# A relational graph layer: ring of eight turns, earlier indices, and selection matrices made with tensor_tensor

## The edit

The ring of the first stage gets eight turns in place of four. The first indices (now four turns' worth) are loaded by SyncE's queue as its first transfer, in place of ScalarE's. `dst_rows` moves to the space of the basis, so its load now waits until the relation matrices are made. The eight probe gathers at the end of GpSimd's second stage go.

`match` makes the four selection matrices of a group with one tensor_tensor (is_equal) over 128 x 512 elements, and `weigh` multiplies them with the weights in a second one, in place of four tensor_scalars that did both. `select_pair` makes both matrices of a pair with one tensor_tensor over 128 x 1024 elements in place of two tensor_scalars.

```diff
-RING = 4
+RING = 8
 RING_AT = 2 * ROW
-ROWS_AT = RING_AT + RING * DIRECT_PER_TURN * F
+RING_END = RING_AT + RING * DIRECT_PER_TURN * F
-HEAD = 8 * DIRECT_PER_TURN
+HEAD = 4 * DIRECT_PER_TURN
...
+ROWS_AT = UNIT
...
         def _(sp):
+            sp.dma_start(direct_src[:, 0:HEAD], src_cols[:, 0:HEAD]).then_inc(s_direct_head, 16)
             sp.dma_start(basis_sb, basis2).then_inc(s_basis, 16)
...
-            sp.dma_start(dst_rows, dst_flat[0:GP * GJ * GE].rearrange("(p n) -> p n", p=GP)).then_inc(s_rows, 16)
...
+            sp.wait_ge(w_product, 1)
+            sp.dma_start(dst_rows, dst_flat[0:GP * GJ * GE].rearrange("(p n) -> p n", p=GP)).then_inc(s_rows, 16)
...
-                for j, rows in enumerate(PROBES):
-                    pool.indirect_dma_start(
-                        out=gathered_rows[0:rows, j, :], out_offset=None, in_=x_rows,
-                        in_offset=bass.IndirectOffsetOnAxis(ap=direct_src[0:rows, j:j + 1], axis=0),
-                    ).then_inc(probed, 16)
-                pool.wait_ge(probed, 16 * len(PROBES))
...
-            act.dma_start(direct_src[:, 0:HEAD], src_cols[:, 0:HEAD]).then_inc(s_direct_head, 16)
...
+            def match(n, s):
+
+                edges = dst_key[:, bass.ds((FIRST_GROUP + n) * GROUP, GROUP)]
+                nc.vector.tensor_tensor(select[:, s, :, :],
+                                        node_iota[:, 0:WINDOW].unsqueeze(1).broadcast_to([P, GROUP, WINDOW]),
+                                        edges.unsqueeze(2).broadcast_to([P, GROUP, WINDOW]),
+                                        ALU.is_equal).then_inc(select_matched, 1)
+
+            def weigh(n, s):
+
+                dve.wait_ge(select_matched, n + 1)
+                edges = weight[:, bass.ds((FIRST_GROUP + n) * GROUP, GROUP)]
+                nc.vector.tensor_tensor(select[:, s, :, :], select[:, s, :, :],
+                                        edges.unsqueeze(2).broadcast_to([P, GROUP, WINDOW]),
+                                        ALU.mult).then_inc(select_ready, 1)
...
-            def select_pair(n, q, j):
-                last = nc.vector.tensor_scalar(pair_select[:, q % 2, j, :], key_iota[:, :],
-                                               direct_key[:, bass.ds(n * PAIR + j, 1)], None, ALU.is_equal)
-                if j == PAIR - 1:
-                    last.then_inc(pair_selected, 1)
+            def select_pair(n, q):
+                edges = direct_key[:, bass.ds(n * PAIR, PAIR)]
+                nc.vector.tensor_tensor(pair_select[:, q % 2, :, :],
+                                        key_iota[:, :].unsqueeze(1).broadcast_to([P, PAIR, KEYS]),
+                                        edges.unsqueeze(2).broadcast_to([P, PAIR, KEYS]),
+                                        ALU.is_equal).then_inc(pair_selected, 1)
...
                         add(0)
-                        select_pair(n, q, 0)
+                        select_pair(n, q)
                         add(1)
-                        select_pair(n, q, 1)
+                        match(n + 1, (q + 1) % 2)
                         add(2)
                         remainder(n, q)
-                        selection(g + 1, (q + 1) % 2)
+                        weigh(n + 1, (q + 1) % 2)
```

More of the change, by code:

```diff
@@ L77 @@
 RES_NODES = NODES_PADDED // RES_CHUNKS
-assert DIRECT_TILES % GROUP == 0 and TURNS % RING == 1 and RES_NODES * RES_CHUNKS == NODES_PADDED
+assert DIRECT_TILES % GROUP == 0 and RES_NODES * RES_CHUNKS == NODES_PADDED
 assert 0 <= GROUPS - FIRST_GROUP - TURNS * QUADS < QUADS
@@ L87 @@
 H_COLUMNS = max(WIDE_WINDOWS * WIDE, N_NODES + WINDOW)
-PROBES = (127, 126, 124, 120, 112, 64, 32, 16)
-ZEROES = [(c, min(c + ZERO_COLUMNS, end)) for begin, end in ((0, RING_AT), (ROWS_AT, H_COLUMNS))
+ZEROES = [(c, min(c + ZERO_COLUMNS, end)) for begin, end in ((0, RING_AT), (RING_END, H_COLUMNS))
           for c in range(begin, end, ZERO_COLUMNS)]
-RING_ZEROES = [(c, min(c + ZERO_COLUMNS, ROWS_AT)) for c in range(RING_AT, ROWS_AT, ZERO_COLUMNS)]
+RING_ZEROES = [(c, min(c + ZERO_COLUMNS, RING_END)) for c in range(RING_AT, RING_END, ZERO_COLUMNS)]
 def stores_due():
@@ L108 @@
 LAST_EDGES = N_EDGES - (GROUPS - 1) * GE
+ROWS_AT = UNIT
+assert ROWS_AT + GJ * GE <= ROW
 BN_STEPS = 10
@@ L153, in gnn_program @@
         dst_i = y_stage[:, TILE_COLUMNS:2 * TILE_COLUMNS].bitcast(i32)
-        direct_rows = h_arena[:, RING_AT:ROWS_AT].rearrange(
+        direct_rows = h_arena[:, RING_AT:RING_END].rearrange(
             "p (s k f) -> p s k f", s=RING, k=DIRECT_PER_TURN)
@@ L281, in gnn_program @@
         group_gathered = [sem(f"group_gathered_{s}") for s in range(RING_GROUPS)]
-        probed = sem("probed")
         select_ready = sem("select_ready")
+        select_matched = sem("select_matched")
         window_summed = sem("window_summed")
@@ L970, in narrow_tail @@
                     g = first + n
-                    if g + 1 < GROUPS:
+                    if g + 1 < GROUPS and first > 0:
+                        match(n + 1, (n + 1) % 2)
+                        weigh(n + 1, (n + 1) % 2)
+                    elif g + 1 < GROUPS:
                         selection(g + 1, (n + 1) % 2)
@@ L980, in _ @@
                 dve.sem_inc(turns_added, 1)
-                selection(FIRST_GROUP, 0)
+                match(0, 0)
+                weigh(0, 0)
                 def both(i):
@@ L988, in both @@
                         n = QUADS * i + q
-                        g = FIRST_GROUP + n
                         adds = q >= 2 and not first
```

## The program it belongs to

```python
W = jnp.einsum('rb,bio->rio', comp, basis)
msg = node_feats[src] * norm
s = jax.ops.segment_sum(msg, etype * N + dst, num_segments=R * N).reshape(R, N, -1)
h = jax.nn.relu(jnp.einsum('rni,rio->no', s, W) + bias)
res = jax.nn.relu(node_feats @ res_w.T + res_b)
y = h + res
mean, var = jnp.mean(y, axis=0), jnp.var(y, axis=0)
z = (y - mean) * jax.lax.rsqrt(var + BN_EPS) * gamma + beta
out = _layernorm(x + z, axis=-1)
```

## Where the time went without the edit

| | before |
|---|---|
| median of 3 runs | 2170.77 us (2164.12 to 2171.86) |
| profiled execution: time, span | 2169.91 us, 2168.1 us |
| GpSimd (POOL) busy | 1581.9 us, 73% |
| TensorE (PE) busy | 1463.0 us, 67% |
| VectorE (DVE) busy | 1232.3 us, 57% |
| ScalarE (ACT) busy | 674.4 us, 31% |
| chain that ended last, by engine | POOL 51%, DMA 21%, issue 16%, DVE 5%, PE 4% |
| L910, selection matrix 128x128 f32, x1044 | 291.3 us busy, 351 ns each |
| L445, the eight probes, x8 | 9.5 us busy, 1184 ns each |

### Profiler output for the unedited kernel

The page is one execution under the profiler, slowest core; times in us unless marked ns, Lnnn a source line. Parts: engine busy times, 40 slices in busy tenths (PEclk is TensorE's granted clock), DMA queues, the critical chain, the costliest instruction groups (busy, mean ns, idle before and its releaser), DMA issues.

```text
span 2168.1 us, 41796 instructions
## 1 busy us (share of the span) xinstructions
PE 1463.0 (67%) x12063; PEld 1040.5 (48%) x12112; DVE 1232.3 (57%) x3936; ACT 674.4 (31%) x1118; POOL 1581.9 (73%) x1605
## 2 busy tenths in 40 slices
PE   5898999899850575576656666666666656666728
PEld 3333333333320465565655555555656555555627
DVE  6766566666640465556555656555565556555664
ACT  4333443333320233323233333233332333323332
POOL 6667676776767777777777777777777777777771
PEclk8999999999985688978899979988797899889769
DMA  9999999999992211111111111111111111111101
GB/s 335 353 406 390 400 399 398 396 398 399 394 347 52 46 38 39 37 39 38 37 39 38 39 37 38 38 37 38 38 39 37 38 38 38 38 37 37 35 9 59
DMA packets 158122, 308.26 MB, mean 142 GB/s; under 512 B 38199, under 2 KB 71982, under 8 KB 157757
## 3 DMA queue, kind: packets, MB, share of 16 engines
q1 hardware_dynamic: 96849, 238.62, 28.6%
q0 software_dynamic: 50400, 51.49, 12.0%
q10 hardware_dynamic: 10842, 17.84, 2.2%
HBM read 82.02 MB, written 225.77 MB: 142 GB/s over the span
## 4 chain that ended last, share of the span: by engine, by line
POOL 51%; DMA 21%; issue 16%; DVE 5%; PE 4%; SPq 2%; ACTq 1%; ACT 0%; DVEq 0%; POOLq 0%
POOL w_high L440 48%; DMA message_table<-y_stage 20%; POOL h_arena L402 2%; DVE y_stage L869 2%; PE psum L621 2%; SPq L349 1%; DMA row_index<-src_cols 1%; DVE y_stage L1102 1%; PE psum L492 1%; PE psum L491 1%; PE psum L493 1%; POOL gathered_rows L445 0%; DVE xT L1088 0%; DMA x_direct<-h_arena 0%; ACT y_stage L671 0%
## 5 line engine op out<-in xcount | busy, mean ns | idle before, releaser
L440 POOL DMA_INDIRECT w_high<-message_table,row_index x1043 | 1041.6, 999 | 318.0 <-issue 318.0
L516 PE MATMUL psum<-y_stage,w_high 128*64 128x128 f32 x2086 | 348.5, 322 | 567.7 <-DMA w_high<-message_table,row_index 482.1
L402 POOL DMA_INDIRECT h_arena<-x_rows,direct_src x520 | 499.6, 961 | 205.1 <-issue 151.3
L516 PEld LDWEIGHTS psum<-y_stage,w_high 128*64 128x64 f32 x2086 | 277.7, 162 | 646.5 <-issue 368.5
L735 ACT COPY y_stage<-psum 128x512 f32<-128x512 f32 x260 | 268.7, 1033 | 309.4 <-PE psum L555 309.4
L869 DVE COPY y_stage<-psum 128x1024 f32<-128x1024 f32 x196 | 239.7, 1224 | 193.5 <-DMA message_table<-y_stage 159.8
L910 DVE TENSOR_SCALAR y_stage<-node_iota,dst_key,weight 128x128 f32<-128x128 f32 x1044 | 291.3, 351 | 80.2 <-ACT h_arena L661 80.2
L541 PE MATMUL psum<-y_stage 128*64 128x256 bf16 x3120 | 318.4, 310 | 4.7 <-issue 3.3
L671 ACT COPY y_stage<-psum 128x1024 f32<-128x1024 f32 x196 | 198.1, 1012 | 385.8 <-DMA message_table<-y_stage 267.5
L491 PE MATMUL psum<-w_lowhigh,x_hl 128*128 128x512 bf16 x735 | 280.5, 382 | 53.1 <-DVE y_stage L869 28.9
L492 PE MATMUL psum<-w_mid,x_hm 128*128 128x512 bf16 x784 | 298.7, 381 | 22.8 <-DVE x_hl L851 17.6
(11 more groups left out here) (87 smaller groups left out, 833.3 us busy)
## 6 DMA issues: line engine op xcount, KB each, us to landing
message_table<-y_stage SPq DMA_DIRECT2D x392, 512.0 KB, 10.7
w_high<-message_table,row_index POOLq DMA_INDIRECT x1043, 2.5
x_direct<-h_arena ACTq DMA_DIRECT2D x65, 256.0 KB, 7.1
y_stage<-x_direct SPq DMA_DIRECT2D x260, 64.0 KB
h_arena<-x_rows,direct_src POOLq DMA_INDIRECT x520
xT<-x2T SPq DMA_DIRECT2D x1, 6144.0 KB, 30.0
out<-y_stage SPq DMA_DIRECT2D x12, 256.0 KB, 2.0
h_arena<-basis SPq DMA_DIRECT2D x1, 2048.0 KB, 8.5
```

The lines of the kernel that those rows point to most:

```text
L402: pool.indirect_dma_start(out=direct_rows[:, s, k, :], out_offset=None, in_=x_rows, in_offset=bass.IndirectOffsetOnAxis(ap=direct_src[:, t ...
L440: pool.indirect_dma_start(out=ring_rows[0:rows, slot * GROUP + k, :], out_offset=None, in_=table, in_offset=bass.IndirectOffsetOnAxis(ap=r ...
L516: last = nc.tensor.matmul(psum[0:F, q * BANK:q * BANK + WINDOW], ring_rows[0:rows, slot * GROUP + k, :], select[0:rows, q % 2, k, :], star ...
```

## On the chip

Change in run time: +8.6%.

The changed kernel takes 2355.94 us (median of 4 runs, 2355.12 to 2357.9) against 2170.55 us beside it: a ratio of 1.0862 (95% interval 1.0839 to 1.0884), 185 us slower. The direction was forecast; the size lies outside the range of 2120 to 2310 us.

What follows compares the result with a forecast made beforehand. The prediction took GpSimd to bound the kernel end to end: 2171 us, minus 46 (ring, indices, tail), plus 115 (155 for gathers held up by tensor_tensors, less 40 for replaced tensor_scalars), gave 2240 us, between 2120 and 2310.

Steps and rivals of the forecast that it cites:

- GpSimd's gathers bound the kernel: Whole kernel: GpSimd's 520 gathers of x rows, then 1043 table gathers, one behind the other, bound it from end to end.
- a tensor_tensor holds a gather up: Table gathers: one meeting a VectorE tensor_tensor waits for its end, taking 1.65 or 2.13 us.
- what the tensor_tensors cost: Second stage: chance meetings cost 0.70 us a group, taken as 0.6; plus 155 us over 260 groups, less 40 for replaced tensor_scalars.
- The two rows that the prediction built on: Profile rows of gathers beside tensor_tensors of 1.22 and 1.78 us, both ending about 0.8 us behind VectorE's instruction.
- the ring: First stage: the longer ring cuts 47.0 us of waits for its stores, giving 40 us.
- the indices: First stage's start: 6.8 us of waiting for the first indices shrinks, giving 4 us.
- the tail: End of GpSimd's second stage: dropping the eight probes gives 2 us.
- The rival, that only tensor_scalar's fast form blocks: Table gathers fall to 950 ns, the time to about 2075 us; chance given for faster 0.24.

## Afterwards

### Why the time rose by more than forecast

**That GpSimd's gathers bound the kernel: right.** The 1043 table gathers wait for nothing but their own issue, before and after; the spans differ by 186.2 us, the gathers' busy time by 222.0 us one way and the first stage by 36.7 us the other.

**That a tensor_tensor holds a gather up: right, and the main cause.** VectorE's new tensor_tensors, two inputs from SBUF each, stop GpSimd's gathers until they end. Between 800 and 2004 us 191 gathers met the longest of them, which makes the pair's matrices, and 145 the one that multiplies by the weights. The mean table gather went from 999 to 1211 ns over 1043 gathers, 222 us. With all selection matrices made by tensor_scalar again, the rest of the change in place, it was 996 ns and the kernel took 2132.39 us. With one input of the longest tensor_tensor read from PSUM, at an unchanged 1.22 us (and a small matmul of each turn left out to free the bank), it was 1065 ns and 2201.38 us. The Trainium skill, SBUF — State Buffer, "Who interferes with whom", says that a VectorE instruction with two SBUF inputs contends with a GpSimd instruction that reads SBUF, its second input coming through a shared read interface. The 155 us that went with the second SBUF input agree; the same section's inference that tensor_tensor leaves descriptor generation alone doesn't carry over to these indirect gathers, which took up to 3.69 us in place of 0.945.

**The step that failed: what the tensor_tensors cost.** The prediction took each meeting as chance, its length and no more: 0.70 us a group, lowered to 0.6, or 155 us. The measured term is larger. The time of the table gathers above 945 ns is 1043 x (1211 - 945) = 277 us; at most 56 us of that was there before, and the prediction took 40 of those as replaced, so the new instructions cost about 277 - 16 = 261 us, 1.0 us a group.

What was missing is that a waiting gather can be passed over by VectorE's next instructions. Of the 191 gathers that met the pair's tensor_tensor, 48 waited behind the two next instructions as well, 1.64 us on average (78.8 / 48), where the other 143 waited 0.53 (75.5 / 143), the very mean that the prediction gives a chance meeting (1.07 / 2). Of the 145 that met the multiplication by the weights, 50 waited for the subtraction behind it too, 0.57 us in place of 0.24. Those extra waits are 48 x 1.11 + 50 x 0.33 = 70 of the 212 us over in that stretch of 200 groups: 0.35 us a group, an estimated 91 us over 260 groups. Without them 142 us are left, 0.71 us a group (6 us of it behind the other, short instructions), next to the 0.70 that the prediction worked out. It then took 0.6, because phases aren't random, which was 26 us the wrong way. The two together are about the 106 us between 155 and 261.

The phases indeed aren't random. VectorE's add waits for TensorE's sum (485.1 us in all), and TensorE for the gathered rows (573.2 us), which ties VectorE's work to the landing of a group's gathers. In the kernel after this came out near chance all the same (336 meetings in 200 groups, 347 by the prediction's reckoning), but it decides what a small delay of VectorE does. When VectorE waited for its own last instruction before it made the group's matrices and before the first subtraction, the kernel took 2214.0 us: no gather that met the pair's tensor_tensor waited past its end, and the multiplication by the weights held up 23 gathers in place of 145. With waits at three other places it took 2294.28, with all five 2210.02. The two waits gave back 142 us, more than the estimated 91 us of extra waits, so the shift had a part in it; no run separates the two. Which overlaps let a gather be passed over the runs don't settle either.

A row of the kernel before hints at the passing over. The gather met the tensor_scalar at 1519.87 and went on, at 1520.62, not at its end (1520.34) but at the end of the tensor_tensor behind it:

```profile
1519.87 0.47 DVE L940 TENSOR_SCALAR y_stage<-key_iota,direct_key 128x512 bf16<-128x512 f32 x1
1519.91 1.52 POOL L440 DMA_INDIRECT w_high<-message_table,row_index  x1 [0.30 <-issue]
...
1520.34 0.28 DVE L947 TENSOR_TENSOR y_stage<-y_stage 128x128 f32<-128x128 f32 x1
```

There are 13 of the kind between 800 and 2004 us of that kernel, 7.4 us over together. The two rows that the prediction built on show a gather held up for the length of one instruction only.

**That the ring would give 40 us, the indices 4 and the tail 2: about 36 us in all, not 46.** The waits for the ring fell from 47.0 to 13.9 us, 33 of the 40, and the first gather starts at 3.44 us in place of 9.77, but 4.9 us more of issue came back between the gathers, so the first stage is 36.7 us shorter. The tail without the eight probes is 1.1 us longer, not shorter: GpSimd now waits for ScalarE's ReLU there, 16.8 us. This part of the change alone made the kernel 38 us faster.

**The rival, that only tensor_scalar's fast form blocks, is refuted.** It asked for table gathers of 950 ns; they took 1211. The tensor_scalars do block a little: between 800 and 2004 us of the kernel before, 131 of the 184 gathers that met one of the pair's tensor_scalars (489 ns) took over 965 ns. With tensor_scalars for all selection matrices the mean is 996 ns against 945, some of it from the short tensor_tensors beside them.

### What to carry to other kernels

Where GpSimd issues indirect DMAs back to back and bounds the kernel, VectorE's instructions with two SBUF inputs, and the tensor_scalars less so, cost time on the path although VectorE is off it. Look at the maximum of the gathers' durations, not the median, and at what VectorE was running when the long ones began. Here six tensor_scalars a group (2132.39 us), one input in PSUM (2201.38) and a wait of VectorE for itself behind the longest instruction and behind the next (2214.0) each cost less than tensor_tensors back to back with two SBUF inputs (2355.94).

Time a transfer-side gain and an engine-side change separately: here 38 us of gain lay hidden under a loss of 224. And when a delay is estimated from single meetings, look in the trace for a case that waited longer than any one instruction explains: the estimate of 0.70 us a group had the single meetings right and missed those.

### What the runs showed of the hardware that was not expected

- A gather that waits for VectorE isn't always next. The longest came early in the second stage of the kernel after: stopped at 695.21 us, it went on 2.74 us later, at the end of L965 (697.96), passed over by four instructions behind select_pair:

```profile
695.08 3.69 POOL L443 DMA_INDIRECT w_high<-message_table,row_index  x1 [0.30 <-issue]
695.14 1.21 DVE L953 TENSOR_TENSOR y_stage<-key_iota,direct_key 128x1024 bf16<-128x1024 f32 x1
...
697.68 0.28 DVE L965 TENSOR_TENSOR y_stage<-y_stage 128x128 bf16<-128x128 f32 x1
```

- Adding two waits to VectorE's program, which was 58% busy, made the kernel 142 us faster (2355.94 to 2214.0). In part that is a matter of who comes first: in that kernel, between 800 and 2004 us, 195 gathers that started no more than 0.03 us behind weigh ran undisturbed, and it was weigh that took longer, a mean of 740 ns over the run against 682 without the waits.
- The long tensor_reduces (up to 2.82 us) don't hold gathers up. In the first stage of the kernel before, 7 gathers met one and none took over 0.95 us; the last of these rows is one of them:

```profile
48.16 0.95 POOL L402 DMA_INDIRECT h_arena<-x_rows,direct_src  x1 [0.30 <-issue]
48.81 2.82 DVE L811 TENSOR_REDUCE base_g<-h_arena 78x5 int32<-78x2560 int32 x1
49.41 0.95 POOL L402 DMA_INDIRECT h_arena<-x_rows,direct_src  x1 [0.31 <-issue]
```
